# A graph network of four layers: a 512-column product per step on TensorE at the end of the relation layer

## What was changed

`keep_busy` is added to TensorE's program of the relation layer. In each step from 104 on, behind the totals and ahead of the parts of the node groups, it multiplies the identity matrix with a constant row of 512 numbers into `ps_r[0]`. No engine reads what it writes. It waits for the last `join`, the last reader of that tile.

```diff
--- before.py
+++ after.py
@@ -766,6 +766,10 @@
                         pe.matmul(ps_a[at % 2][0:J * R, SHARE:SHARE + J * TCOLS], attn[:, c % 2, i, :, :].rearrange("p j r -> p (j r)"),
                                   onehot[:, at % 2, :, :].rearrange("p j n -> p (j n)"), start=True, stop=True, skip_group_check=True).then_inc(summed, 1)
 
+                def keep_busy():
+                    pe.wait_ge(joined, Q)
+                    pe.matmul(ps_r[0][:, :, :].rearrange("p j f -> p (j f)"), ident[:, :], iota[:, :], start=True, stop=True, skip_group_check=True)
+
                 def turn_rows(c):
                     pe.wait_ge(repeated, c + 1)
                     hold(pe, leaned, c)
@@ -847,6 +851,8 @@
                         columns(c - 1)
                     if 0 <= t - AHEAD < Q:
                         total_up(t - AHEAD)
+                    if t >= Q:
+                        keep_busy()
                     if late == 5 and 1 <= c <= NCH:
                         lay_ends(c - 1)
                     if part == 2:
```

## The program it belongs to

```python
src, tgt = (edge_index[0], edge_index[1])
rel_in = jnp.concatenate([node_features[src], node_features[tgt]], axis=1)
h = jnp.zeros_like(node_features)
for r in range(R):
    mask = edge_type == r
    rel_t = _lrelu(rel_in @ W_R[r] + b_R[r])
    Q = rel_t @ W_Q[r] + b_Q[r]
    K = rel_t @ W_K[r] + b_K[r]
    V = rel_t @ W_V[r] + b_V[r]
    e = _lrelu(jnp.concatenate([Q, K], axis=1) @ a_w + a_b)[:, 0]
    e_m = jnp.where(mask, e, -1e+30)
    seg_max = jax.ops.segment_max(e_m, tgt, num_segments=num_nodes)
    seg_max = jnp.where(seg_max > -1e+29, seg_max, 0.0)
    ex = jnp.where(mask, jnp.exp(e - seg_max[tgt]), 0.0)
    denom = jax.ops.segment_sum(ex, tgt, num_segments=num_nodes)
    attn = ex / jnp.maximum(denom[tgt], 1e-16)
    h = h + jax.ops.segment_sum(V * attn[:, None], tgt, num_segments=num_nodes)
return jax.nn.elu(h)
```

## The kernel as it stood

| | |
|---|---|
| time, median of 3 runs | 3147.07 us (3144.44 to 3147.68) |
| time of the profiled execution | 3158.36 us |
| its span | 3156.3 us |
| mean granted TensorE clock | 0.662 |
| last expansion starts | 812.8 us |
| last total starts | 919.0 us |

### One profiled run, no edit

How to read it: one execution, slowest core, us unless ns; L and a number is a source line. 1 busy time by engine, 2 the same in 40 slices (tenths; PEclk the granted TensorE clock), 3 DMA queues, 4 the chain that set the end, 5 groups by cost and what they waited for, 6 DMA issues and landing times. The chain is left out here.

```text
span 3156.3 us, 39401 instructions
## 1 busy us (share of the span) xinstructions
PE 2104.6 (67%) x9903; PEld 1696.7 (54%) x9903; DVE 1615.3 (51%) x4408; ACT 1175.8 (37%) x3337; POOL 1682.6 (53%) x1704
## 2 busy tenths in 40 slices
PE   5336787878773788787883356676777656555367
PEld 2235676666662667666662256565655433333267
DVE  4246777686741234423232334657677654454256
ACT  2245556465321223233331234444445322222144
POOL 3366656565204566565642666666646666666600
PEclk9655555555555889898996555555567765665589
DMA  6644434343103222232321444444432222222255
GB/s 227 222 140 125 126 109 133 113 127 112 42 9 86 60 71 80 67 83 66 83 61 58 126 120 120 116 124 115 126 94 73 74 72 76 68 75 70 64 194 179
DMA packets 244607, 322.35 MB, mean 102 GB/s; under 512 B 105346, under 2 KB 160931, under 8 KB 243045
## 3 DMA queue, kind: packets, MB, share of 16 engines
q0 software_dynamic: 66560, 163.90, 18.2%
q1 hardware_dynamic: 177797, 155.67, 16.2%
HBM read 257.60 MB, written 63.38 MB: 102 GB/s over the span
## 5 line engine op out<-in xcount | busy, mean ns | idle before, releaser
L1319 POOL DMA_INDIRECT e_gathered<-msg_src_table,src_idx x416 | 398.6, 958 | 414.8 <-POOLq L364 152.4
L693 POOL DMA_INDIRECT e_gathered<-rel_src_table,rel_idx x416 | 424.7, 1021 | 326.2 <-issue 270.5
L1868 POOL DMA_INDIRECT e_kv<-kv_table,src_idx x416 | 409.6, 985 | 305.6 <-issue 199.3
L1882 POOL DMA_INDIRECT rows_by_src<-e_kv,e_row x416 | 424.0, 1019 | 231.2 <-issue 200.2
L1956 PE MATMUL e_ps_q<-e_window,e_spread 64*128 64x128 f32 x1664 | 348.3, 376 | 140.8 <-ACT e_spread L2093 88.0
L1956 PEld LDWEIGHTS e_ps_q<-e_window,e_spread 64*128 64x128 f32 x1664 | 304.3, 273 | 212.5 <-issue 203.1
L2091 ACT ACTIVATE e_spread<-e_offsets,e_minus_lane 64x512 f32<-64x512 f32 x208 | 149.0, 716 | 559.0 <-remote 325.9
L751 PE MATMUL e_ps_r<-e_window,e_spread 64*128 64x128 f32 x832 | 209.5, 428 | 159.1 <-DMA e_window<-rel_dst_table 118.0
L1991 PE MATMUL e_ps_a<-e_onehot,e_weighted 128*128 128x66 f32 x832 | 187.5, 400 | 139.8 <-DVE e_weighted L2239 61.4
L751 PEld LDWEIGHTS e_ps_r<-e_window,e_spread 64*128 64x128 f32 x832 | 180.4, 317 | 185.8 <-DMA e_window<-rel_dst_table 126.3
L1582 DVE TENSOR_TENSOR e_shifted<-e_ps_m,e_b 128x512 f32<-128x512 f32 x104 | 71.8, 691 | 375.1 <-PE e_ps_m L1417 186.5
(11 more groups left out here) (445 smaller groups left out, 4292.3 us busy)
## 6 DMA issues: line engine op xcount, KB each, us to landing
n_rows<-rows_by_src SPq DMA_DIRECT2D x26, 1032.0 KB
e_offsets<-group_offsets SPq DMA_DIRECT2D x208, 128.0 KB
e_keys<-tile_keys SPq DMA_DIRECT2D x104, 128.0 KB
e_window<-rel_dst_table SPq DMA_DIRECT2D x416, 32.0 KB
e_mixed<-in_edge_attr_dram SPq DMA_DIRECT2D x103, 128.0 KB
rel_src_table<-t_up SPq DMA_DIRECT2D x5, 2560.0 KB
e_gathered<-rel_src_table,rel_idx POOLq DMA_INDIRECT x416
e_gathered<-msg_src_table,src_idx POOLq DMA_INDIRECT x416
```

The source lines that it names most:

```text
L693: pool.indirect_dma_start(gathered[:, q % GS, j, :], None, rel_table, bass.IndirectOffsetOnAxis(ap=rel_idx[:, q * J + j:q * J + j + 1], ax ...
L1319: pool.indirect_dma_start(gathered[:, q % GS, j, :], None, msg_table, bass.IndirectOffsetOnAxis(ap=src_idx[:, q * J + j:q * J + j + 1], ax ...
L1868: pool.indirect_dma_start(kv[:, q % RING, j, :], None, kv_table, bass.IndirectOffsetOnAxis(ap=src_idx[:, q * J + j:q * J + j + 1], axis=0) ...
L1882: pool.indirect_dma_start(in_order, bass.IndirectOffsetOnAxis(ap=row[:, q // 2 % RS, q % 2 * J + j:q % 2 * J + j + 1], axis=0), kv[:, slot ...
```

## On the chip

The edit cost 0.64% of the run time.

The changed kernel takes 3168.6 us in the median of 10 runs (3160.68 to 3176.55), the kernel before 3147.82 us (3138.04 to 3158.9): a ratio of 1.0064 with the interval 1.0046 to 1.0082, or 14 to 26 us more. The change makes the kernel slower, and by less than one per cent.

A forecast was written before the change was run, and what follows sets the result against it. TensorE at the low clock was taken to bind from 860 us, a serial chain from 920, and the layer's closing barrier to pass all on: 10 + 10 - 3 - 7 + 2 = +12 us; predicted 3158 us, range 3128 to 3182.

The forecast's parts named there:

- The clock rises: Relation layer's tail: the clock stays low until products of 256 columns raise it near 890 us; totals then take 1.11, not 1.98 us.
- the alternating steps: Steps where VectorE and TensorE take turns: at the low clock some ten pay 1.4 us each, about +10 us.
- the prediction's way to the other side: Clock rises in the first changed steps or from 853 us and holds: -18 us, 3129 us; faster by over 0.2% had 0.27.
- Products beside the sums of the fourth group: Steps with sums, TensorE's busy 20 us from 860: five added products pay the whole 2.05 us each, +10 us.
- The clock holds: From near 890 up to 920 us, the wide added products keep the clock high: -3 us.
- The serial chain of joint product and sums: Serial tail from 920 to 945 us: some 20 us of work mostly at the high clock, -10, with three products -7 us.
- Before the last tables: End of the relation layer: the two added products ahead of the last tables cost +2 us.

## Looking back

### Why the prediction was right in its sign and wrong in its terms

The change puts 32 matmuls that nobody reads into TensorE's program, one per step, over the last 150 us of the relation layer. The prediction said +11 us, in a range of -19 to +35 us, and slower with 0.57. Measured were 0.64% (14 to 26 us) in the first ten runs and 0.39% (6 to 18 us) in a second set of twelve.

**What cost the time.** The products take TensorE's time in a stretch where it is either the engine that the others wait for or takes turns with VectorE. The layer's tail, from 138.7 us, became 148.8 us in one trace and 149.9 us in another of the same kernel. With two products per step it became 156.2 us, with only the first 22 products, nearly all beside totals and sums that follow at once, 145.4 us, and with only the last 10, half of them in waits, 136.6 us. With 32 products of 8 columns instead of 512 it became 143.1 us, and with these behind the layer's last tables it stayed at 138.7 us. The loss follows the number, the width and the place of the products. That is shown, for 10 to 11 us of it.

The parts don't add, as 6.7 and -2.1 us make 4.6 and not 10. The difference lies mostly in when the clock rises and falls. The first stretch, with the same instructions each time, took 30.6 us at a mean clock of 0.78 in the kernel with the first 22 products, and 32.6 us at 0.71 and 34.1 us at 0.65 in two executions of the changed kernel; before it took 31.0. Joint product and sums took 22.4 us at 0.69 in the changed kernel and 19.9 us at 1.00 in the one with the last 10 products. Why the clock rose and fell where it did stays open.

**What remains.** That the longer program costs another 10 us in the next layer didn't come back. The first trace had 10.7 us more in the next layer; the second trace of the same kernel had the 744 us of before there, and a kernel with 32 extra small matmuls behind the layer had 739 us. The tail's 10 to 11 us (0.32 to 0.36%) lie inside the second interval (0.20 to 0.58%) and below the first (0.46 to 0.82%). Up to some 10 us of the first set aren't located; a single trace can't show them, as one untouched layer alone varied by 17 us between executions. In all seven comparisons with added products the whole grew by more than the tail, by 1 to 10 us, also where the products stood behind the layer (7.5 us, of which 3.9 passed at its barrier). So a cost of a few microseconds outside the tail isn't excluded; whether there is one, and why, stays open.

**The clock rises: right, but much earlier than said.** The prediction let the clock rise only near 890 us, after products of 256 columns, and priced the alternating steps at +10 us. In the trace it rose at 825 us, after the second added product; a product then took 1.12 us instead of 2.08, and the totals 1.11 instead of 1.98. In the second trace it rose after the third. The first alternating stretch therefore lost 1.6 us (3.0 in the second trace). This was the prediction's way to the other side, 18 us faster, and it didn't make the kernel faster: a product costs 1.0 us at the high clock (825.86 to 826.83), and the totals with their share save as much (2.26 us from 815.78 to 818.04, 1.27 us from 829.90 to 831.17). Where both fit, VectorE sets the pace: a wait of 0.73 us for its marks remained, with the product ahead of it.

**Products beside the sums of the fourth group: right place, oversized.** Five full products at the low clock were to cost 10 us, each the 2.05 us of its record. From start to start one held TensorE for 1.87 us. The stretch lost 4.4 us (5.6 in the second trace, where the clock was 0.55): four products stand inside it, and the clock was 0.68 on its mean instead of 0.50. TensorE was busy 31.5 of its 34.2 us, so nothing else could hide them. This stretch is the largest single part of the loss.

**The clock holds: wrong.** From 890 us on it was to stay high and give back 3 us up to the last totals. It fell again around waits of 2.4 to 3.3 us on VectorE: after one of 2.45 us the totals took 1.76 us, and the two products up to 919 us took 2.08 us each. The stretch from 882.6 us to the joint product lost 2.2 us (1.0 in the second trace). The wait of 4.3 us ahead of the joint product took up four products at the high clock at no cost, one more than had been counted.

**The serial chain of joint product and sums: the step that failed worst.** It was to run in half its time at the high clock, -10 us, or -7 us with three products. It lost 1.5 us (1.4 in the second trace). The clock fell during it, to 0.69 on its mean, though TensorE was busy for all of its 22.35 us: a product took 1.12 us at its start and 1.92 us after two sets of sums. But that isn't the main reason. With the 10 late products alone the clock was 1.00 throughout, and the chain with its three products was only 0.9 us shorter than before, not 7. The sums took 15.4 us, without the two products among them, instead of 17.25. The reason is the weight operand: the sums load 128 columns that lie 20 or 5 numbers apart, and such a load took 334 ns at 1.2 GHz and 332 ns at 2.4 GHz. A load of adjacent columns took 333 and 192 ns. With adjacent columns in their place a set of sums took 3.15 us at the low clock and 1.72 us at the high one. The whole group took 16.1 us at the low clock and, without the products, 9.8 us where the clock was high from the second of its five sets on. So a doubled clock was worth 1.9 us of 17.25 in the very stretch that had been counted on to pay.

The Trainium skill, in "TensorE: Matmul & The Clock Gate", Part 1, says that the throttled state is the default and that activity releases it, to twice the rate; the trace agrees in the products' own 2.08 and 1.12 us, and in the totals. In "SBUF — State Buffer", under "Door 1: The DMA port swizzle" in the section "SBUF: two separate sides", the Trainium skill says that SBUF has lines of 16 bytes and that each access to a new line pays a penalty. Numbers 5 or 20 floats apart lie on a new line each time, and at the high clock the runs agree: with the stride alone changed, the load took 332 ns instead of 192. That the lines are the reason isn't shown, as no run has a stride within a line. At the low clock no penalty showed in the load itself, 334 against 333 ns, and only a small one in a set of sums, 3.40 against 3.15 us.

**Before the last tables:** +2 us was said and 0.4 us measured. The sum, +12, is near the tail's +10 by luck, because errors of both signs met. By the first trace the steps at the low clock were priced 8 us and 6 us too high, and the gain at the high clock was priced 13 to 14 us too high.

### What to carry to other kernels

A higher TensorE clock is worth only what the instructions on the path gain by it, so look first at what those instructions do: here totals with adjacent weights fell from 1.98 to 1.11 us, but sums with strided weights from 3.40 to 3.03 us. Work that is added to hold the clock must stand in a wait that it doesn't outlast (four products in the 4.3 us before the joint product cost nothing, one between totals and sums did), and beside totals one product per step at the high clock cost 1.0 us, as much as it gave back. If strided weights bind, laying them out side by side comes first: only then did the sums follow the clock, 3.15 to 1.72 us a set. In the layer's tail the late products then saved 3.4 us (136.3 to 132.9 us), with strided weights 2.1 us (138.7 to 136.6 us), each from single traces.

### What was not expected of the hardware

- Weight loads of 128x128 float32 took 333 ns (adjacent) and 334 ns (strided) at the low clock, and 192 against 332 ns at the high clock.
- A matmul of 8 columns held TensorE for 0.45 us at the low clock, with weight loads of 333 ns in the median, where one of 512 columns held it for 1.87 us from start to start.
- At the same place of the program the clock rose after one added product (the kernel with the first 22 alone), after two and after three (two executions of the changed kernel).
- The clock fell in the middle of the strided sums though TensorE was busy without a wait: 0.69 on the mean of 22.35 us, and 1.00 over the same sums in the kernel with the last 10 products alone.
